# Normalising the rotated queries and keys on VectorE from a single buffer instead of on GpSimd from two

**Trace summary.** The page is one execution under the profiler, slowest core; times in us unless marked ns, Lnnn a source line. Parts: engine busy times, 40 slices in busy tenths (PEclk is TensorE's granted clock), DMA queues, the critical chain, the costliest instruction groups (busy, mean ns, idle before and its releaser), DMA issues. The chain is left out here.

```text
span 2347.2 us, 40557 instructions
## 1 busy us (share of the span) xinstructions
PE 2102.4 (90%) x15567; PEld 1162.6 (50%) x15567; DVE 1477.1 (63%) x2995; ACT 1195.3 (51%) x2166; POOL 646.3 (28%) x964
## 2 busy tenths in 40 slices
PE   6999997896998997999699999989877957999999
PEld 3765764573765775445122222244445735455454
DVE  7886876557886876204788888450297677057650
ACT  5775772354874873311378877732143643242521
POOL 6643651115643650001643443000004010000000
PEclk9999998898999999999699999999978987999999
DMA  4000000001000000000311111000000110000000
GB/s 146 4 6 3 4 6 7 3 3 51 4 6 3 4 6 30 1 0 5 101 52 36 53 42 46 2 10 0 5 0 16 28 52 10 1 1 1 0 10 9
DMA packets 47682, 45.17 MB, mean 19 GB/s; under 512 B 33026, under 2 KB 37826, under 8 KB 46722
## 3 DMA queue, kind: packets, MB, share of 16 engines
q1 hardware_dynamic: 38386, 34.90, 4.9%
q0 software_dynamic: 9104, 7.68, 1.3%
HBM read 34.18 MB, written 4.46 MB: 16 GB/s over the span
## 5 line engine op out<-in xcount | busy, mean ns | idle before, releaser
L2309 DVE TENSOR_REDUCE fa_top<-psum 128x1 f32<-128x1024 f32 x256 | 299.4, 1217 | 45.7 <-PE psum L2208 45.7
L2285 ACT ACTIVATE fa_prob<-psum 128x512 f32<-128x512 f32 x512 | 275.1, 598 | 93.0 <-PE psum L2250 92.6
L758 POOL TENSOR_TENSOR turn_a<-turn_a,turn_b 128x1024 f32<-128x1024 f32 x64 | 151.5, 2368 | 121.4 <-DVE turn_b L991 121.4
L2176 POOL DMA_DIRECT2D area_a<-fa_parts_dram x240 | 133.1, 558 | 138.7 <-issue 138.3
L2250 PE MATMUL psum<-fa_stack_q,fa_stack_k 74*128 74x512 bf16 x512 | 157.5, 389 | 3.1 <-ACT fa_prob L2285 2.3
L549 DVE TENSOR_TENSOR scaled<-psum,area_b 128x512 f32<-128x512 f32 x8 | 5.5, 691 | 213.1 <-PE psum L518 213.1
L988 DVE TENSOR_TENSOR turn_a<-psum,direct 128x512 f32<-128x512 f32 x128 | 87.7, 685 | 81.9 <-POOL qk L769 53.4
L2263 PE MATMUL psum<-fa_prob,fa_pair_v 128*32 128x512 f32 x1024 | 137.2, 608 | 0.0
L786 PE MATMUL psum<-area_a,zt 128*128 128x512 f32 x256 | 129.3, 628 | 4.4 <-ACT zt L1196 2.7
L769 POOL TENSOR_TENSOR qk<-turn_a,norm 128x512 f32<-128x512 f32 x128 | 130.8, 1043 | 5.0
L3600 PE MATMUL psum<-hidden_a,area_b 128*128 128x512 f32 x256 | 112.5, 592 | 0.0
(11 more groups left out here) (400 smaller groups left out, 4673.3 us busy)
## 6 DMA issues: line engine op xcount, KB each, us to landing
area_b<-in_L_ffn SPq DMA_DIRECT2D x2, 2888.0 KB, 9.4
fa_stack_q<-fa_parts_dram SPq DMA_DIRECT2D x144, 32.0 KB
fa_stack_k<-fa_parts_dram SPq DMA_DIRECT2D x144, 32.0 KB
area_a<-fa_parts_dram POOLq DMA_DIRECT2D x120, 32.0 KB, 2.3
fa_parts_dram<-fa_prob SPq DMA_DIRECT2D x12, 256.0 KB, 2.7
area_a<-in_L_ffn SPq DMA_DIRECT2D x1, 2482.0 KB, 18.2
moved_halves<-y SPq DMA_DIRECT2D x16, 127.0 KB
area_a<-fa_parts_dram POOLq DMA_DIRECT2D x120, 16.0 KB, 2.3
```

Source lines behind the costliest of these rows:

```text
L758: nc.gpsimd.tensor_tensor(turn_a[:, g % 2], turn_a[:, g % 2], turn_b[:], ALU.add).then_inc(rotary_sums.handle, 1)
L2176: pool.dma_start(to[at:at + D, :, :], parts_dram[b, which, pair[which]].rearrange("(h d) t -> d h t", d=D)[:, 2 * q:2 * q + 2, tokens]).th ...
L2285: nc.scalar.activation(prob[:, (2 * s + j) % RING, half * CHUNK:(half + 1) * CHUNK], slot_bank("scores", n), ACT.Exp, scale=float(D) ** -0 ...
L2309: nc.vector.tensor_reduce(top[:, g % 2, j, t:t + 1], psum[:, 2 * j:2 * j + 2, :].rearrange("p a n -> p (a n)"), AX.X, ALU.max, negate=True ...
```

**Timings so far.**

- time, median of 3 runs: 2349.63 us (2349.39 to 2352.35)
- the profiled execution's own time: 2349.39 us
- its span in the trace: 2347.2 us
- TensorE matmul busy: 2102.4 us, 90%
- VectorE busy: 1477.1 us, 63%
- ScalarE busy: 1195.3 us, 51%
- GpSimd busy: 646.3 us, 28%
- `turn_a` and `turn_b` sum, L758, GpSimd: 64 x 2368 ns
- norm product, L769, GpSimd: 128 x 1043 ns
- first and last start of L769: 20.8 us and 871.0 us

**Computes.**

```python
def l2norm(t):
    return t / jnp.clip(jnp.linalg.norm(t, axis=-1, keepdims=True), 1e-12)
...
def _layer(x, wqkv, qs, ksc, wo, lg, lb, w1, b1, w2, b2):
    h = shift_token(x)
    qkv = h @ wqkv
    q, k, v = jnp.split(qkv, 3, axis=-1)
    q, k, v = (to_heads(q), to_heads(k), to_heads(v))
    q = l2norm(q) * qs
    k = l2norm(k) * ksc
    q, k = rotary_xpos(q, k)
    o = local_attention(q, k, v)
    o = o.transpose(0, 2, 1, 3).reshape(b, n, INNER)
    x = x + o @ wo
    ...
```

**Change tried.** The product of the rotated values with the norm moves from GpSimd (two instructions of 128x512 per tile, one for queries and one for keys) to VectorE (one instruction of 128x1024). `turn_a` goes from two buffers to one, so the rotary products of a tile wait until the norm product of the tile before is done. The transposes of a tile start when the whole of `qk` is there. VectorE's order gets the new product ahead of the rotary products of the next tile; for the first tile of the second layer it stands ahead of the last `dve_feed`.

```diff
--- before.py
+++ after.py
@@ -674,7 +674,7 @@
         square_sum = sb("square_sum", [P, 2, 2 * H])
         log_sum, guess = sb("log_sum", [P, 2 * H]), sb("norm_guess", [P, 2, 2 * H])
         refine, norm = sb("refine", [P, 2 * H]), sb("norm", [P, 2, 2 * H])
-        turn_a, turn_b = sb("turn_a", [P, 2, 2 * H, D]), sb("turn_b", [P, 2 * H, D])
+        turn_a, turn_b = sb("turn_a", [P, 2 * H, D]), sb("turn_b", [P, 2 * H, D])
         qk = sb("qk", [P, 2 * H, D])
         q_t = sb("q_t", [P, K, P])
 
@@ -746,7 +746,7 @@
             nc.gpsimd.tensor_scalar(refine[:], refine[:], -0.5, 1.5, ALU.mult, ALU.add).then_inc(refined.handle, 1)
             pool.wait_ge(*refined.at(3 * g + 3))
             if g >= 2:
-                pool.wait_ge(*rotated.at(2 * (g - 1)))
+                pool.wait_ge(*rotated.at(g - 1))
             nc.gpsimd.tensor_tensor(norm[:, p], refine[:], guess[:, p], ALU.mult).then_inc(norms.handle, 1)
             pool.wait_ge(*norms.at(g + 1))
 
@@ -755,19 +755,8 @@
                 return
             g = l * TILES + n
             pool.wait_ge(*products.at(2 * g + 2))
-            nc.gpsimd.tensor_tensor(turn_a[:, g % 2], turn_a[:, g % 2], turn_b[:], ALU.add).then_inc(rotary_sums.handle, 1)
+            nc.gpsimd.tensor_tensor(turn_a[:], turn_a[:], turn_b[:], ALU.add).then_inc(rotary_sums.handle, 1)
             pool.wait_ge(*rotary_sums.at(g + 1))
-
-        def pool_norm_qk(pool, l, n):
-            if not inside(n):
-                return
-            g = l * TILES + n
-            for s in range(2):
-                if g:
-                    pool.wait_ge(*qk_turned.at(2 * (g - 1) + s + 1))
-                half = slice(s * H, (s + 1) * H)
-                nc.gpsimd.tensor_tensor(qk[:, half], turn_a[:, g % 2, half], norm[:, g % 2, half].unsqueeze(2).to_broadcast([P, H, D]),
-                                        ALU.mult).then_inc(rotated.handle, 1)
 
         def pe_qk(pe, l, n):
             if not inside(n):
@@ -800,10 +789,10 @@
             if not inside(n):
                 return
             g = l * TILES + n
+            pe.wait_ge(*rotated.at(g + 1))
             if l and n == 0:
                 pe.wait_ge(*gated.at(l * UPS))
             for s in range(2):
-                pe.wait_ge(*rotated.at(2 * g + s + 1))
                 if n:
                     pe.wait_ge(*products.at(2 * (l * TILES + min(n + 1, TILES - 1)) + s + 1))
                 for k in range(K):
@@ -975,23 +964,31 @@
                 return
             g = l * TILES + n
             if g:
-                dve.wait_ge(*rotary_sums.at(g))
+                dve.wait_ge(*rotated.at(g))
             else:
                 dve.wait_ge(*tables.at(6))
-            if g >= 2:
-                dve.wait_ge(*rotated.at(2 * (g - 1)))
             if l and n == 0:
                 dve.wait_ge(*tables.at(6 * (l + 1)))
             t = n % SEQ_TILES
             for s in range(2):
                 dve.wait_ge(*squared.at(2 * g + s + 1))
-                nc.vector.tensor_tensor(turn_a[:, g % 2, s * H:(s + 1) * H, :], qk_banks[:, s, :].rearrange("p (h d) -> p h d", d=D),
+                nc.vector.tensor_tensor(turn_a[:, s * H:(s + 1) * H, :], qk_banks[:, s, :].rearrange("p (h d) -> p h d", d=D),
                                         direct[:, s, t:t + 1, :].to_broadcast([P, H, D]), ALU.mult)
                 partner = qk_banks[:, s, :].rearrange("p (h a d) -> p h a d", h=H, a=2)[:, :, ::-1, :]
                 last = nc.vector.tensor_tensor(turn_b[:, s * H:(s + 1) * H, :].rearrange("p h (a d) -> p h a d", a=2), partner,
                                                cross[:, s, t:t + 1, :].to_broadcast([P, H, D]).rearrange("p h (a d) -> p h a d", a=2),
                                                ALU.mult)
                 last.then_inc(products.handle, 1)
+
+        def dve_norm_qk(dve, l, n):
+            if not inside(n):
+                return
+            g = l * TILES + n
+            if g:
+                dve.wait_ge(*qk_turned.at(2 * g))
+            dve.wait_ge(*norms.at(g + 1))
+            dve.wait_ge(*rotary_sums.at(g + 1))
+            nc.vector.tensor_tensor(qk[:], turn_a[:], norm[:, g % 2].unsqueeze(2).to_broadcast([P, 2 * H, D]), ALU.mult).then_inc(rotated.handle, 1)
 
         def dve_shift(dve, l, n):
             if not inside(n):
@@ -1231,7 +1228,6 @@
                     for n in range(TILES):
                         pool_rotary_sum(pool, l, n)
                         pool_norm(pool, l, n)
-                        pool_norm_qk(pool, l, n)
                         if l == 0 and n == 0:
                             first.pool_root(pool, 1)
                             first.pool_root(pool, 2)
@@ -1403,12 +1399,14 @@
                         dve.wait_ge(*stream_there.at(16 * (CHUNKS - 1)))
                         first.dve_stats(dve, 1)
                         first.dve_stats(dve, 2)
+                        dve_norm_qk(dve, l, 0)
                         dve_rotary(dve, l, 1)
                     dve_square_sum(dve, l, 1)
                     if l == 0:
                         first.dve_normalise(dve, 1)
                         first.dve_normalise(dve, 2)
                     dve_shift(dve, l, 0)
+                    dve_norm_qk(dve, l, 1)
                     dve_rotary(dve, l, 2)
                     dve_square_sum(dve, l, 2)
                     if l == 0:
@@ -1417,6 +1415,7 @@
                         if n:
                             dve_shift(dve, l, n)
                         dve_norm_values(dve, l, n - 1)
+                        dve_norm_qk(dve, l, n + 2)
                         dve_rotary(dve, l, n + 3)
                         dve_add(dve, l, n - 2)
                         dve_square_sum(dve, l, n + 3)
@@ -1466,13 +1465,15 @@
                     if l == 1:
                         dve_residual(dve, 2)
                     dve_gate(dve, l, 3, 2)
+                    if l == 0:
+                        dve_norm_qk(dve, 1, 0)
                     dve_feed(dve, l, 3)
                     if l == 0:
                         dve_rotary(dve, 1, 1)
                     if l == 1:
                         dve_residual(dve, 3)
         first.close()
-        for tally in (qk_made, squared, products, rotated, qk_turned, qk_taken):
+        for tally in (qk_made, squared, products, qk_turned, qk_taken):
             tally.done += 2 * TILES
         first_cleared.done += BATCH
         refined.done += 6 * TILES
```

**Predicted.** The prediction took VectorE and ScalarE, in a cycle of waits, to bound the tile loop, with TensorE almost full. Steady tiles (3 to 5 us) plus layer starts (4 to 9 us) gave likeliest +9 us: 2358.5 us, range 2350.5 to 2368.

**Effect.** Run time went up by 0.55%.

The changed kernel takes 2363.22 us (median of 5 runs, 2360.92 to 2367.77) against 2349.63 us before (median of 5 runs, 2346.57 to 2354.57): a ratio of 1.0055, 95% interval 1.0041 to 1.0069, which is 9.6 to 16.2 us more. The profiled execution took 2362.19 us, its span is 2360.3 us.

A forecast was written before the change was run, and what follows sets the result against it.

The forecast's parts named there:

- The forecast of slower: Whole kernel: 2358.5 us, likeliest +9 us; chances 0.74 slower, 0.19 within 0.2%, 0.07 faster.
- the forecast's own sum: Whole kernel: steady tiles' 3 to 5 us plus layer starts' 4 to 9 us, given as +7 to +14 us.
- The ring: Tile loop: a cycle of waits through VectorE and ScalarE sets the pace, rotary products starting every 8.52 us.
- GpSimd's relief: Tile loop: taking 2.04 us of work per tile off GpSimd buys nothing, as GpSimd does not set the pace.
- The steady tile: About 52 tiles: the 1.34 us idle piece swallows nearly all the new pass, leaving 0.05 to 0.1 us each.
- The starts: Starts of the four layer passes: no slack, so net 1 to 3 us lost at each, 4 to 9 us in all.
- The first step: Second layer's start: norm, then pass, then tile 2's products, which start near 755.5 instead of 753.65, 2 us later.
- The rival side: Layer starts: TensorE's slack absorbs the delay, earlier key and query tiles save 0.8 us each; about 2346 us, faster given 0.07.

**Why the prediction was right, and where it was short.**

**The main cause.** The changed kernel takes 2363.22 us against 2349.63 us because the norm pass (the product of the rotated values with the norm, 1.225 us on VectorE) now stands in one line with the rotary products instead of running beside them on GpSimd. In the steady tile there was an idle piece of 1.34 us that took almost all of it; at the starts of the four layer passes nothing did, and there the products of the next tile, GpSimd's sum and norm behind them, and the pass and products behind that norm all came later. In what follows an interval is the time from the start of one tile's softmax maximum to the next, 15 in each of the four layer passes; the first two of each pass are called the starts. With the changed kernel's order, waits and single buffer left as they are and only the pass cut from 16 heads to one (the other 15 stay without normalisation), the kernel took 2346.28 us (0.9987 of before, 0.9977 to 0.9997), and the 60 intervals fell from 542.9 to 529.5 us, against 528.8 us before the change. So 13.4 of the 14.1 us hang on the length of the pass in that place. What is left of order and waits is 1.9 us at the starts, and the steady tiles of that kernel are 1.2 us shorter in all than before.

**The forecast of slower, about +9 us with a range of 2350.5 to 2368 us.** It held: the time was 2363.22 us, 13.6 us more, and the ratio 1.0055 (1.0041 to 1.0069). The range was wider than the forecast's own sum of +7 to +14 us, and the measured 13.6 us lie at the upper end of that sum. In the traces the intervals give 14.1 us, the delay of the first tile 0.95 us and the stretches between the layer passes 0.3 us; what follows the last tile took 2.2 us less, a difference of a size that other kernels show there too (1462.5 to 1469.7 us in eight traces).

**The ring, and GpSimd's relief being worth nothing.** The prediction said that the steady tile hangs on VectorE and ScalarE and not on GpSimd. It held: GpSimd lost 127.8 us of work and the tile did not become shorter. Where GpSimd had no pass and VectorE only that of one head, the steady tile was 8.494 us against 8.520 us, so the relief was worth some 0.03 us per tile. The profile of the kernel before puts the 1.34 us ahead of the products down to GpSimd's pass, which misleads:

```profile
802.21 1.09 ACT L892 ACTIVATE squares<-psum 128x512 f32<-128x512 f32 x2
...
802.95 0.69 DVE L988 TENSOR_TENSOR turn_a<-psum,direct 128x512 f32<-128x512 f32 x1 [1.34 <-POOL qk L769]
```

With its two buffers that kernel lets the products of a tile wait only for the pass of two tiles earlier, which was long done. What they waited for were ScalarE's squares: the products start 0.74 us after the squares do, and 0.70 us after them in the kernel with the pass of one head, where the profile names the squares.

The two norm passes of a tile took 2 x 1.043 us there; the page of groups of the changed kernel has 1.225 us for the one on VectorE. The Trainium skill, VectorE: DVE Perf Modes, section "The TRN2 errata", gives (N + 151) / 0.96 ns for an fp32 `tensor_tensor` add of N elements per partition. For 1024 elements, and a multiplication in place of the add, that makes an estimate of 1224 ns; the trace agrees, with 1225 ns.

**The steady tile, 0.05 to 0.1 us longer, 3 to 5 us in all.** It held in size: 8.520 to 8.601 us, 3.6 us over 44 intervals. The mechanism was nearly right: the products do wait for the end of the pass, because the sum buffer is single. With the sum in two buffers again and nothing else changed they start 1.14 us after the pass starts instead of 1.26 us, the tile is 8.529 us, and the kernel takes 2357.56 us. Not foreseen was that tiles of 8.68 and 8.50 us take turns: in one VectorE waits 0.24 us for the norm, in the next it has no idle piece left and is itself the limit.

**The starts, 1 to 3 us each, 4 to 9 us in all, was the term that was too small.** Four times 1 to 3 us would be 4 to 12 us. The eight intervals of the starts measured +10.5 us, and the first tile came 0.95 us later besides. At the start of a second layer the first interval went from 14.12 to 16.95 us and the second from 7.84 to 8.50 us. The first step was sized well: norm, pass and products in a row put the end of tile 2's products 1.92 us later, where about 2 us had been forecast (products from 755.5 us; in the trace they start at 766.59, which is 755.58 once the 11.01 us are taken off by which this layer starts later). What the sum left out is that the same thing happens again one tile on. Before, VectorE sat idle for 3.96 us ahead of the products of tile 3; that looks like room for a pass of 1.2 us, but tile 2's norm was ready only at its end (760.74, the products start at 761.22), so the pass could not use it. In the changed kernel VectorE waits 3.61 us for that norm, then does the pass, then the products, and the delay grows from 1.92 to 2.83 us, which is what the first interval lost. The forecast also took the delay to go through TensorE's transposes, which wait for the products. They do wait, 5.24 us, but the way that ended last was another: products of tile 2, GpSimd's sum (to 771.56), the norm of tile 2 (to 773.71), the pass, the products of tile 3.

**The clock in the same stretch.** TensorE's granted clock falls from 1.00 to 0.50, its level of 1.2 GHz, around each start, after the engine has been idle; its idle time before the transposes was 3.23 us before and 5.24 us after. The windows of a second layer's start, first of the kernel before, then of the changed one (stretch, its length, then the busy us and count of each engine, PEclk, DMA share and GB/s):

```profile
757.00:759.00 2.00, 2.00 (x6) 0.97 (x5) 0.27 (x1) 1.15 (x3) 1.84 (x2) 0.50 0.03 8
759.00:761.00 2.00, 2.00 (x5) 0.81 (x4) 0.00 (x0) 0.90 (x3) 1.04 (x5) 0.80 0.00 0
761.00:764.00 3.00, 3.00 (x59) 2.29 (x59) 2.78 (x5) 2.47 (x5) 2.08 (x3) 1.00 0.01 3
```

```profile
768.00:770.00 2.00, 1.96 (x8) 1.58 (x9) 2.00 (x3) 0.59 (x1) 0.79 (x1) 0.50 0.03 8
770.00:772.00 2.00, 2.00 (x5) 0.97 (x4) 0.19 (x1) 0.65 (x2) 1.81 (x2) 0.50 0.00 0
772.00:775.00 3.00, 3.00 (x12) 1.55 (x12) 1.20 (x1) 1.56 (x4) 0.86 (x4) 0.80 0.00 0
```

The clock is the third number from the end. The query and key matmuls of tile 3 run at 0.50 to 0.80 in both, and took 2.33 us for four before and 2.62 us after. That looks like 0.3 us of the loss, but it is none in the changed kernel. Its two second layers differ in just this, and their first intervals do not (16.94 us for the first of them, 16.95 us for the second). The first:

```profile
231.65 3.01 PE L775 MATMUL psum<-area_a,zt 128*128 128x512 f32 x4
...
233.66 0.60 ACT L881 ACTIVATE squares<-psum 128x512 f32<-128x512 f32 x1 [1.30 <-PE psum L775]
...
233.71 1.23 DVE L991 TENSOR_TENSOR qk<-turn_a,norm 128x1024 f32<-128x1024 f32 x1 [3.60 <-POOL norm L750]
```

The second:

```profile
771.74 2.62 PE L775 MATMUL psum<-area_a,zt 128*128 128x512 f32 x4
...
773.60 0.60 ACT L881 ACTIVATE squares<-psum 128x512 f32<-128x512 f32 x1 [1.14 <-PE psum L775]
...
773.80 1.22 DVE L991 TENSOR_TENSOR qk<-turn_a,norm 128x1024 f32<-128x1024 f32 x1 [3.61 <-POOL norm L750]
```

In both the first squares are ready before the pass ends, so the products wait for the pass and not for the matmuls. With two buffers the same four matmuls took 1.88 us in one second layer and 3.10 us in the other, and both first intervals are 16.69 us. In the kernel before, the products of tile 3 do wait for the squares, and there the first intervals are 14.02 and 14.12 us with 2.21 and 2.33 us for the four matmuls. So at a start the slower clock costs the kernel before a little, and the changed kernel nothing that these traces show.

**The rival side, starts 0.8 us shorter each and 2346 us.** It did not come. The shorter pass (1.2 for 2.04 us) helps only where nothing but the pass is waited for. At each start the transposes also wait for the products of the next tile, and these now come after the pass.

**What the runs add.** Putting the products first does not save the starts: with two buffers and the products ahead of the pass there, the kernel took 2360.78 us and its 60 intervals 538.3 us, against 2357.56 us and 538.5 us with two buffers alone. The next norm came 0.85 us earlier, but GpSimd's sum took 3.20 us instead of 2.36 us beside the pass, and the products of tile 3 then waited 0.57 us for ScalarE's squares. Putting only the passes of the first three tiles of each layer back on GpSimd gave 2351.96 us (1.0013 of before, 1.0004 to 1.0023) and took 6.0 us off the starts; its steady tile of 8.606 us stays unexplained, and the first layers' first interval stayed at 17.24 us (16.39 and 15.81 us before), behind matmuls that took 3.78 and 2.76 us instead of 2.07 and 1.98 us. With a useless product of the same length added on VectorE to the kernel before, the starts lost 6.0 us, and the kernel took 2356.74 us (1.0023, 1.0007 to 1.0038): length alone makes at most 6.0 of the 10.5 us, since that product also collided with GpSimd's. The rest comes only when the pass waits for the norm and is itself waited for; how it divides between these two was not measured. With the sum buffer made single in the kernel before and the passes left on GpSimd, the kernel took 2408.22 us and the steady tile 9.308 us: there the products wait for GpSimd's pass.

**What to carry to other kernels.**

Idle time in front of an instruction is room for new work only if that work's own inputs are ready when the idle piece begins: compare the end of the input with the start of the idle piece, in the steady tile and again in each of the first tiles of a pass. When the profile names a releaser, check it against the kernel's waits: the one named can be a thing that merely ended at that time. Work that leaves one engine for another no longer runs beside what the second engine does, so where something waits for both (here TensorE's transposes, and GpSimd's sum and norm of the next tile), price the sum and not the longer of the two. A single buffer is as cheap as the engine behind its wait: 0.07 us per tile where the same engine frees it just before, 0.79 us where a slower engine does.

**What the runs showed of the hardware.**

- VectorE and GpSimd can hold each other up for most of an instruction. With a useless product added on VectorE, that 128x1024 product with both inputs in SBUF took 2.75 us instead of 1.22 us when it began under GpSimd's sum of 2.36 us, and GpSimd's 128x16 product took 1.31 us instead of 0.22 us when it began with VectorE's. With the products put first at the starts, GpSimd's sum took 3.20 us when it began 0.23 us after the pass. The Trainium skill, SBUF — State Buffer, section "Who interferes with whom", says that a VectorE instruction with two SBUF inputs contends with a GpSimd instruction that reads SBUF; the trace agrees. In the changed kernel the pass, of that kind, never grew beyond 1.26 us in 64 times, since GpSimd's sum waits for the products that follow it; but in the opening two roots on GpSimd took 3.08 us beside it instead of 2.03 us.
- Instructions on VectorE that do not wait for each other start closer together than their durations: 1.14 us apart for 1.23 us. A wait for the end of the instruction just ahead takes that 0.1 us away.
- The part of the program that no change touched moves by more than most of these effects: from the last softmax maximum of the touched block to the end it was 1462.5 to 1469.7 us in eight traces of eight kernels, while nearly every steady tile of the kernel before lay between 8.51 and 8.53 us.
